# ScalarE root for the token norms, the first key projection in halves, the keys' transposes moved up, 18 warming matmuls, two loads on another queue

## The diff under test

- The reciprocal root of the four token tiles becomes a Sqrt on ScalarE (one for the context, one for the own tokens) and a reciprocal on VectorE. All of VectorE's work on the tokens is put ahead of its work on keys_t, and both context tiles of keys_t go to ScalarE.
- The first context projection is done in two halves of 128 columns, each with the wait for its own tile, behind both transposes of the own tokens.
- The four transposes of keys_t move from behind the third context projection to ahead of the second; the first latent projection goes to sim1 instead of u_bank.
- 18 warming matmuls instead of 29 ahead of the transposes, and 2 new ones between the transposes of the context and those of the own tokens.
- The small tensors and the first pair's weights are loaded by ScalarE's queue; the last two pairs' weights come as two loads instead of one.
- The scaling of the first queries goes from VectorE to ScalarE, and Tanh on ScalarE goes behind the first latent keys.

```diff
-WARM_LOADS, WARM_NORM, WARM_TURNED = 29, 3, 3
+WARM_LOADS, WARM_KEYS, WARM_NORM, WARM_TURNED = 18, 2, 3, 3
...
-        key_banks = [(k_bank, u_bank), (l_bank, l_bank), (k_bank, l_bank), (k_bank, l_bank)]
+        key_banks = [(k_bank, sim[1]), (l_bank, l_bank), (k_bank, l_bank), (k_bank, l_bank)]
...
-            sp.dma_start(small[:], small_in).then_inc(ld_small, 16)
-            sp.dma_start(qk[:, 0, KEY:TURNED], qk_in[:, 0]).then_inc(ld_qk_first, 16)
             sp.dma_start(rope[:], rope_in).then_inc(ld_rope, 16)
-            sp.dma_start(qk[:, 1, KEY:TURNED], qk_in[:, 1]).then_inc(ld_qk_second, 16)
-            sp.dma_start(qk[:, 2:NP, KEY:TURNED], qk_in[:, 2:NP]).then_inc(ld_qk_rest, 16)
+            for p in range(1, NP):
+                sp.dma_start(qk[p][:, KEY:TURNED], qk_in[:, p]).then_inc(ld_qk[p], 16)
...
+                if p:
+                    T.matmul(key_banks[p][0][:, 0:S], qk[p][:, KEY, :], keys_t[:, CONTEXT], start=True, stop=True).then_inc(kc_ok, 1)
+                    return
+                for t in range(QT):
+                    pe.wait_ge(ctx_t_ok, t + 1)
+                    last = T.matmul(key_banks[p][0][:, tile(t)], qk[p][:, KEY, :], keys_t[:, tile(t)], start=True, stop=True)
+                last.then_inc(kc_ok, 1)
...
-            pe.wait_ge(norm_ok[1], 1)
-            T.transpose(l_bank[:, 0:P], normed[:, OWN, :], ident).then_inc(lat_tr, 1)
-            pe.wait_ge(ld_qk_first, 16)
-            pe.wait_ge(ctx_t_ok, QT)
+            keep_warm(WARM_KEYS)
+            for t, turned in enumerate((l_bank, y_bank)):
+                pe.wait_ge(norm_ok[1], t + 1)
+                T.transpose(turned[:, 0:P], normed[:, OWN + t, :], ident).then_inc(lat_tr, 1)
             project_context(0)
-            pe.wait_ge(norm_ok[1], QT)
-            T.transpose(y_bank[:, 0:P], normed[:, OWN + 1, :], ident).then_inc(lat_tr, 1)
             pe.wait_ge(lat_t_ok, 1)
             project_queries(0)
             pe.wait_ge(lat_t_ok, QT)
             project_latents(0)
+            for kt in range(KT):
+                last = T.transpose(u_bank[:, tile(kt)], keys_t[:, tile(kt)], ident)
+            last.then_inc(keys_tok_tr, 1)
             project_context(1)
             project_queries(1)
             scores(0)
             project_latents(1)
-            pe.wait_ge(ld_qk_rest, 16)
             project_queries(2)
             project_context(2)
-            for kt in range(KT):
-                last = T.transpose(u_bank[:, tile(kt)], keys_t[:, tile(kt)], ident)
-            last.then_inc(keys_tok_tr, 1)
             project_latents(2)
...
+            act.dma_start(small[:], small_in).then_inc(ld_small, 16)
+            act.dma_start(qk[0][:, KEY:TURNED], qk_in[:, 0]).then_inc(ld_qk[0], 16)
+            act.wait_ge(eps_ok, 2)
+            A.activation(eps_std[:], eps[:], ACT.Sqrt)
+            for part, scale in enumerate((1.0, 1.0 + EPS)):
+                ts = slice(part * QT, (part + 1) * QT)
+                act.wait_ge(moments_ok[part], QT)
+                A.activation(std[:, ts], mv[:, ts, 1], ACT.Sqrt, scale=scale, bias=eps[:, part:part + 1]).then_inc(std_ok[part], 1)
             act.wait_ge(ld_small, 16)
-            A.activation(tanh_gates[:], gates, ACT.Tanh).then_inc(gates_ok, 1)
-            act.wait_ge(ctx_tr, QT)
-            A.activation(keys_t[:, tile(1)], trp[1][:, 0:P], ACT.Identity, scale=affine_x[:, 0:1], bias=affine_x[:, 1:2]).then_inc(ctx_t_ok, 1)
+            for t in range(QT):
+                act.wait_ge(ctx_tr, t + 1)
+                A.activation(keys_t[:, tile(t)], trp[t][:, 0:P], ACT.Identity, scale=affine_x[:, 0:1], bias=affine_x[:, 1:2]).then_inc(ctx_t_ok, 1)
+            query_scale(0)
             act.wait_ge(kl_ok, 1)
             A.activation(k_latents[:, 0], key_banks[0][1][:, 0:S], ACT.Copy).then_inc(lat_ok[0], 1)
+            A.activation(tanh_gates[:], gates, ACT.Tanh).then_inc(gates_ok, 1)
             softmax_exp(0)
...
             dve.wait_ge(ld_ctx, 16)
             for t in range(QT):
-                ctx(V.bn_stats(bn6[:, t, :], tokens[:, t, :]))
...
+                token_stats(t)
+            token_moments(0)
             dve.wait_ge(ld_x, 16)
...
+            for t in range(QT, KT):
+                token_stats(t)
+            token_rstd(0)
+            token_moments(1)
+            norm(0)
+            token_rstd(1)
+            norm(1)
...
-            for t in range(QT):
-                norm(t, ctx)
-                root_step(ROOT_STEPS - BEHIND + t, *lat_root)
-            root_step(ROOT_STEPS - 1, *lat_root)
             dve.wait_ge(ld_small, 16)
-            dve.wait_ge(ctx_tr, 1)
-            V.tensor_scalar(keys_t[:, tile(0)], trp[0][:, 0:P], affine_x[:, 0:1], affine_x[:, 1:2], ALU.mult, ALU.add).then_inc(ctx_t_ok, 1)
-            for t in range(QT, KT):
-                norm(t, lat)
             for t, turned in enumerate((l_bank, y_bank)):
                 dve.wait_ge(lat_tr, t + 1)
...
             rope_products(0)
-            query_scale(0)
             rope_products(1)
```

More of the change, by code:

```diff
@@ L83, in flamingo_kernel @@
         rope = sb("rope", [P, 2, S])
-        qk = sb("qk", [P, NP, 3, P])
+        qk_tile = sb("qk", [P, NP, 3, P])
+        qk = [qk_tile[:, p] for p in range(NP)]
         wvo_raw = sb("wvo_raw", [P, NP, 2, D])
@@ L91, in flamingo_kernel @@
         mv = sb("mv", [P, KT, 2])
-        var = sb("var", [P, KT])
-        root_t = sb("root_t", [P, KT])
-        root_q = sb("root_q", [P, 2, KT])
+        eps = sb("eps", [P, 2])
+        eps_std = sb("eps_std", [P, 2])
+        std = sb("std", [P, KT])
         rstd = sb("rstd", [P, KT])
@@ L158, in flamingo_kernel @@
         vo_banks = (u_bank, y_bank)
-        key_banks = [(k_bank, u_bank), (l_bank, l_bank), (k_bank, l_bank), (k_bank, l_bank)]
+        key_banks = [(k_bank, sim[1]), (l_bank, l_bank), (k_bank, l_bank), (k_bank, l_bank)]
         query_banks = [trp[0][:, 0:2 * P], y_bank[:, 0:2 * P], y_bank[:, 2 * P:], trp[1][:, 0:2 * P]]
         ld_ctx, ld_x, ld_small, ld_rope, ld_wvo, ld_b2 = (sem(f"ld_{n}") for n in ("ctx", "x", "small", "rope", "wvo", "b2"))
-        ld_qk_first, ld_qk_second, ld_qk_rest = sem("ld_qk_first"), sem("ld_qk_second"), sem("ld_qk_rest")
+        ld_qk = [sem(f"ld_qk{p}") for p in range(NP)]
         ones_ok = sem("ones_ok")
@@ L167, in flamingo_kernel @@
         ld_w12 = [sem(f"ld_w12_{e}") for e in range(E)]
-        ctx_step = sem("ctx_step")
-        lat_step = sem("lat_step")
+        eps_ok = sem("eps_ok")
+        stats_ok = [sem("ctx_stats_ok"), sem("lat_stats_ok")]
+        moments_ok = [sem("ctx_moments_ok"), sem("lat_moments_ok")]
+        std_ok = [sem("ctx_std_ok"), sem("lat_std_ok")]
+        rstd_ok = [sem("ctx_rstd_ok"), sem("lat_rstd_ok")]
         norm_ok = [sem("norm_ctx_ok"), sem("norm_lat_ok")]
@@ L262, in project_context @@
             def project_context(p):
-                if p == 1:
-                    pe.wait_ge(ld_qk_second, 16)
-                elif p:
+                pe.wait_ge(ld_qk[p], 16)
+                if p > 1:
                     pe.wait_ge(rope_mul, 1 if p == 2 else p)
-                T.matmul(key_banks[p][0][:, 0:S], qk[:, p, KEY, :], keys_t[:, CONTEXT], start=True, stop=True).then_inc(kc_ok, 1)
+                if p:
[5 more added lines that the diff above has]
+                last.then_inc(kc_ok, 1)
             def project_latents(p):
@@ L276, in project_latents @@
                     pe.wait_ge(lat_ok[p - 1], 1)
-                T.matmul(key_banks[p][1][:, 0:S], qk[:, p, KEY, :], keys_t[:, LATENTS], start=True, stop=True).then_inc(kl_ok, 1)
+                T.matmul(key_banks[p][1][:, 0:S], qk[p][:, KEY, :], keys_t[:, LATENTS], start=True, stop=True).then_inc(kl_ok, 1)
             def project_queries(p):
@@ L281, in project_queries @@
                 for v, w in enumerate((QUERY, TURNED)):
-                    last = T.matmul(query_banks[p][:, tile(v)], qk[:, p, w, :], keys_t[:, tile(OWN)], start=True, stop=True)
+                    last = T.matmul(query_banks[p][:, tile(v)], qk[p][:, w, :], keys_t[:, tile(OWN)], start=True, stop=True)
                 last.then_inc(q_mm, 1)
@@ L472, in value_output, with query_scale @@
                              ACT.Copy, scale=tanh_gates[:, 0:1]).then_inc(vo_ok[c], 1)
+            def query_scale(p):
+                act.wait_ge(q_mm, 3 if p == 1 else p + 1)
+                A.activation(queries[:, p], query_banks[p].rearrange("p (v q) -> p v q", v=2), ACT.Copy, scale=SCALE).then_inc(q_ok[p], 1)
             def softmax_exp(h):
@@ L496, in relu @@
                                  ACT.Relu, bias=b1[:, e * HT + t:e * HT + t + 1]).then_inc(relu_ok, 1)
+            act.dma_start(small[:], small_in).then_inc(ld_small, 16)
[6 more added lines that the diff above has]
+                A.activation(std[:, ts], mv[:, ts, 1], ACT.Sqrt, scale=scale, bias=eps[:, part:part + 1]).then_inc(std_ok[part], 1)
             act.wait_ge(ld_small, 16)
```

(45 more changed lines are left out.)

## The program it belongs to

```python
xn = layer_norm(x, gamma_x, beta_x)          # x here: the context, 256 tokens
ln = layer_norm(latents, gamma_l, beta_l)    # latents: _layernorm(x), 256 tokens
q = (ln @ Wq) * scale
k = concat(rope(xn @ Wk), ln @ Wk)           # 8 heads of 64
v = concat(xn @ Wv, ln @ Wv)
x = x + tanh(g_xattn) * (softmax(q @ k.T) @ v @ Wo)
x = x + tanh(g_ffn) * moe(_layernorm(x))     # 8 experts, 128 -> 512 -> 128, top 2 of 8
```

## Baseline

| what | value |
|---|---|
| median of 3 runs | 54.42 us (54.23 to 54.86) |
| the profiled execution's own time | 54.08 us |
| its span on the slowest core (core 6) | 52.4 us |
| spans of cores 0 to 7 | 51.7, 51.9, 51.9, 52.1, 51.7, 51.7, 52.4, 51.6 us |
| mean granted TensorE clock of a core | 1.000, core 5 0.998 |
| PE busy | 48.0 us (92%) in 373 instructions |
| DVE busy | 33.5 us (64%) |
| ACT busy | 25.8 us (49%) |
| POOL busy | 7.3 us (14%) |

### One profiled run, no edit

The page is one execution under the profiler, slowest core; times in us unless marked ns, Lnnn a source line. Parts: engine busy times, 40 slices in busy tenths (PEclk is TensorE's granted clock), DMA queues, the critical chain, the costliest instruction groups (busy, mean ns, idle before and its releaser), DMA issues.

```text
span 52.4 us, 1064 instructions; the slowest of 8 cores (51.6 to 52.4 us)
## 1 busy us (share of the span) xinstructions
PE 48.0 (92%) x373; PEld 42.5 (81%) x373; DVE 33.5 (64%) x114; ACT 25.8 (49%) x75; POOL 7.3 (14%) x15
## 2 busy tenths in 40 slices
PE   1999958999999999999899999999999999999910
PEld 1777636886989888879799998879999999999900
DVE  0079947854989877499595761985799875104530
ACT  3501030200894298799895633020089999577000
POOL 4100440700000000000000000000000039981000
PEclk9999999999999999999999999999999999999999
DMA  0495999989999899993000000000000000000001
GB/s 0 139 162 77 295 235 272 241 266 354 344 363 347 254 347 310 394 316 135 0 0 0 0 0 19 0 0 0 0 0 0 0 0 0 0 0 0 13 0 50
DMA packets 2725, 6.46 MB, mean 123 GB/s; under 512 B 416, under 2 KB 1312, under 8 KB 2720
## 3 DMA queue, kind: packets, MB, share of 16 engines
q1 hardware_dynamic: 2720, 6.39, 41.0%
HBM read 6.32 MB, written 0.07 MB: 122 GB/s over the span
## 4 chain that ended last, share of the span: by engine, by line
PE 85%; DVE 9%; issue 1%; POOL 0%; POOLq 0%
PE sim L345 13%; PE sim L359 8%; PE trp L359 7%; PE trp L306 5%; PE l_bank L373 5%; PE k_bank L373 5%; DVE neg_max L555 5%; PE sim L294 4%; PE y_bank L373 3%; PE l_bank L277 3%; PE k_bank L269 3%; PE sim L298 3%; PE sim L296 2%; DVE pt_lo L565 2%; PE y_bank L340 2%; PE trp L282 2%
## 5 line engine op out<-in xcount | busy, mean ns | idle before, releaser
L345 PE MATMUL sim<-warm 128*128 128x256 bf16 x35 | 7.0, 383 | 1.0 <-POOL warm L788 1.0
L345 PEld LDWEIGHTS sim<-warm 128*128 128x128 bf16 x35 | 4.7, 138 | 2.7 <-POOL warm L788 1.0
L476 ACT ACTIVATE probs<-sim,neg_max 128x512 f32<-128x512 f32 x6 | 4.1, 684 | 4.8 <-DVE neg_max L555 4.8
L804 POOL TENSOR_TENSOR b_parts<-b,r_w 128x1024 f32<-128x1024 f32 x1 | 1.9, 1896 | 32.3 <-DVE r_w L768 32.3
L565 DVE TENSOR_TENSOR pt_lo<-trp,pt_hi 128x512 fp32r<-128x512 f32 x8 | 5.4, 686 | 1.1 <-ACT pt_hi L481 1.0
L555 DVE TENSOR_REDUCE neg_max<-sim 128x1 f32<-128x512 f32 x6 | 3.9, 684 | 2.3 <-PE sim L298 2.3
L495 ACT ACTIVATE hidden<-up_scaled,small 128x128 f32<-128x128 f32 x12 | 3.7, 388 | 3.2 <-DVE up_scaled L706 3.2
L481 ACT ACTIVATE pt_hi<-trp 128x512 fp32r<-128x512 f32 x8 | 4.7, 596 | 0.7 <-PE trp L306 0.6
L306 PE MATMUL trp<-ident,probs 128*128 128x128 f32 x32 | 4.7, 275 | 0.2 <-DVE pt_lo L565 0.2
L306 PEld LDWEIGHTS trp<-ident,probs 128*128 128x128 f32 x32 | 3.7, 141 | 0.9 <-issue 0.7
L495 ACT ACTIVATE hidden<-trp,small 128x128 f32<-128x128 f32 x12 | 3.4, 363 | 1.3 <-PE k_bank L373 0.6
(11 more groups left out here) (171 smaller groups left out, 111.3 us busy)
## 6 DMA issues: line engine op xcount, KB each, us to landing
w<-in_w SPq DMA_DIRECT2D x8, 512.0 KB, 11.9
wvo_raw<-in_wvo SPq DMA_DIRECT2D x1, 512.0 KB, 6.9
b<-in_b SPq DMA_DIRECT2D x1, 512.0 KB, 15.6
tokens<-in_tokens SPq DMA_DIRECT2D x2, 128.0 KB, 2.2
qk<-in_qk SPq DMA_DIRECT2D x2, 128.0 KB, 3.7
rope<-in_rope SPq DMA_DIRECT2D x1, 256.0 KB, 4.3
qk<-in_qk SPq DMA_DIRECT2D x1, 256.0 KB, 5.8
out_x<-y_acc SPq DMA_DIRECT2D x1, 64.0 KB, 1.6
```

What stands on the lines that cost most here:

```text
L345: T.matmul(sim[0][:, tile(0, 2)].rearrange("p (t q) -> p t q", q=P), warm[:], warm[:].rearrange("p (t q) -> p t q", t=1).broadcast_to([P, ...
L476: A.activation(probs[:, h % 4, :], score_banks[h][:], ACT.Exp, bias=neg_max[:, h:h + 1], accum_out=sums[:, h:h + 1]).then_inc(exp_ok, 1)
```

## Expected

Up to the first scores a serial start (warming matmuls, late own-token norm) was taken as the bound. Savings of 2.0 us plus up to 0.4 us, less 0.6 us for the clock, gave a gain near 1.6 us: 52.8 us, range 51.9 to 54.0 us.

## Timing with the edit

Change in run time: +2.9%.

The changed kernel took 56.05 us (median of 5 executions, 55.82 to 56.93) beside 54.51 us for the kernel before in the same comparison: 1.029 times the time before, with a 95% interval of 1.021 to 1.037. It is slower by about 1.5 us. The profiled execution took 56.40 us with a span of 53.5 us on core 4.

What follows compares the result with a forecast made beforehand.

Steps and rivals of the forecast that it cites:

- TensorE is free near 4.8 us: At the start: dropping 18 of 29 warming matmuls, 3.75 of 6.04 us, frees TensorE near 4.8 us.
- The first context norm at 4.7 us, the own tokens' at 5.6 us: Token norms, with root on ScalarE and reciprocal on VectorE: own tokens normed 2.1 us ahead of 7.73 us.
- The first scores near 9.0 us: End of the start: first scores begin near 9.0 us instead of 11.00 us, 2.0 us earlier.
- Late cores at half rate, 0.5 to 1.5 us on the slowest core, of which I take 0.6 us: Projections: late cores may run at half rate until 8 to 10 us; 0.6 us was subtracted from the gain.
- The keys' transposes in the start, where TensorE waits anyway for the rope products, give up to 0.4 us more: Moving the keys' transposes, 0.44 us of the chain at 14.01 us, into the start saves up to 0.4 us.
- A reload of ScalarE's table delays the first softmax: ScalarE's table reload for Tanh and Exp delays the first softmax; part of the slower case of 54.8 us.
- The strongest way to the other side: Lower rate into pair two's dense scores doubles 2.4 us of chain, plus table reload: 54.8 us; slower by over 1%: 0.06.

## Looking back

### Why the prediction was wrong

The prediction was 52.8 us (51.9 to 54.0 us), faster by 1.6 us; the kernel took 56.05 us against 54.51 us, slower by 1.5 us.

The main cause is that the change starves TensorE in the microseconds in which it must stay busy to get and to keep its full clock. With 18 warming matmuls it is done at 5.0 us, and with the tokens landing late it has nothing to do until 6.2 to 6.5 us on the worst cores. Three of the four cores with such a late start (0, 4 and 6) then run projections at 1.2 GHz; core 1, with the same wait, does not. On the slowest core, core 4, the transposes started 1.05 us later than on the best core, and the way from there to the first scores took 1.58 us more at the lower rate; the first scores started at 12.07 us instead of 9.44 us, and 10.93 us on the slowest core before. The forecast had 9.0 us, and the 3.07 us between are 0.44 us that even the best core needed more, 1.05 us of late start and 1.58 us of lower rate. Restoring the 29 warming matmuls alone brought the changed kernel to 54.58 us (two executions at 54.0 us, two at 55.2 us), with no fall of the clock on any core, and cutting them to 18 in the kernel before, nothing else touched, brought that from 54.64 to 56.75 us.

Step by step:

- "TensorE is free near 4.8 us": right, it was 4.5 to 5.1 us. But being free was counted as a gain, and it is the loss.
- "The first context norm at 4.7 us, the own tokens' at 5.6 us": right for the root itself. With the two loads back behind the tokens they start at 4.3 to 4.6 and 5.1 to 5.4 us. In the changed kernel they start at 4.9 to 6.0 and 5.7 to 6.8 us, because the tokens land 3.5 us after their issue instead of 2.2 us. The move of two loads to ScalarE's queue was in the diff and had no term in the sum: this is the step that failed first. Made alone in the kernel before, it took 54.64 to 56.76 us; undone alone in the changed kernel, it brought 56.05 to 54.71 us. On core 4 of the changed kernel the context's root was ready at 4.92 us and its reciprocal ran at 5.66 us, behind VectorE's wait for the own tokens. That the transfers hinder each other is read from the landing times; the move also let the rope tables be issued 0.93 us sooner (1.69 instead of 2.62 us), and a second queue and sooner traffic were not told apart. The Trainium skill, "DMA: Bandwidth & Descriptors", section "Queues, rings and completion order", has each DMA engine take turns between its queues; the trace agrees in that the tokens, first in their own queue, land later once a second queue is filled, which by itself does not show turn-taking.
- "The first scores near 9.0 us": 9.44 us at best, on a core whose tokens came in time and whose clock held. That core ended at 50.8 us, 0.8 us ahead of the best before and 1.6 us ahead of the slowest. The forecast gain exists there.
- "Late cores at half rate, 0.5 to 1.5 us on the slowest core, of which I take 0.6 us": half of the mechanism was right, and the size was the second step that failed. The lower rate cost 1.58 us on the slowest core, where the sum had taken 0.6 us off. The prediction thought only of cores whose clock had not yet risen; the trace shows two of these (0 and 6, first scores at 11.12 and 11.62 us). The slowest core was of another kind, which the prediction did not have: it had risen and fell back to 0.50. In five executions 11 of 40 cores show such a fall, against 7 of 160 in twenty executions of the kernel before. With eight cores and the slowest one setting the time, the price had to be taken from the upper end, not from the middle.
- The fewer warming matmuls and the moved loads were in the same change, and they share a gap that no term of the sum held. The late tokens turned a gap behind the warming matmuls of at most 0.48 us into one of 1.1 to 1.4 us on six of the eight cores. With the loads back alone and 18 warming matmuls the kernel took 54.71 us, and half of the executions still had a core fall, behind a wait of 1.61 us for the first pair's weights in the one that was traced. With 29 warming matmuls and the loads back it took 54.11 us, 0.4 us better than before by the ratio of 0.993.
- "The keys' transposes in the start, where TensorE waits anyway for the rope products, give up to 0.4 us more": not found, and there was no such wait: in the kernel before TensorE works from 8.04 us to the first scores without a gap in the chain. The transposes now take 0.44 us of the chain ahead of the first scores, and the way behind them is 41.4 us instead of 41.5 us. On the best core the chain there runs through 1.27 us of two score maxima and VectorE's copy of the latent keys (0.34 us) before TensorE goes on, where before it was TensorE's own work, the transposes among it, without a gap: what they left free became a wait.
- "A reload of ScalarE's table delays the first softmax": it did not. The load took 1.28 us, from 10.39 to 11.67 us on the slowest core, and ScalarE later waited 2.50 us for the first maximum.
- The strongest way to the other side, late cores at the lower rate into the scores of the second pair, named the clock as the danger and gave 54.8 us; the chance of 0.06 was far too low for a mechanism whose first half, a core still at the lower rate after 4 us of work, stood in the trace of the kernel before: 7 warming matmuls between 4 and 5 us on the slowest core, 12 on another.

What stays open: the time of a run lies 1.7 to 2.2 us above its longest span before and 1.8 to 2.9 us in the changed kernel, which no view here splits further. In the two profiled executions the spans differ by 1.1 us (53.5 and 52.4 us) and the times by 2.3 us (56.40 and 54.08 us). Not tried was the changed kernel with the context's reciprocal ahead of the wait for the own tokens, and which of the two moved loads hinders the tokens more was not tried.

### What to carry to other kernels

Count the filler matmuls as part of the critical resource: before any are removed, compare the time at which TensorE would run dry with the latest time, over all cores, at which real work arrives, and keep filling until then. When a load moves to another queue, price the loads that were ahead of it too, since the first ones are no longer alone. And a start that is bound by several things at once gives back only the distance to the next one: here norms that were ready 1.1 us earlier were worth 0.4 us at most, because the warming up itself set the pace.

### What the runs showed of the hardware

- What TensorE did before the clock fell to 0.50: in the changed kernel it waited 1.43 us and was then busy for 0.58 us of the microsecond from 6 to 7 us (core 4, 0.50 from 8.2 us); in the kernel before with the loads moved it waited 1.08 and 0.62 us (core 0); in the kernel before with 18 warming matmuls 0.93 and 0.57 us (core 5). The fall shows later, when TensorE is busy again. It does not follow the length of the wait: core 2 of the changed kernel waited 1.42 us and core 3 of the kernel before with the loads moved 2.17 us, and both kept a clock of 1.00.
- The time at which the rate first rises differs from core to core: the 29 warming matmuls of the kernel before took 4.62 us on core 5 and 6.04 us on core 6 of one execution.
- A core that has not yet risen is recorded with a granted clock of 1.00. The row of the granted clock shows falls; that a core is still at the lower rate must be read from the pace of its matmuls, 0.85 us for a group that takes 0.43 us at the full rate.
- With a load of 31 KB and one of 128 KB moved to a second queue, and those behind them issued sooner, two loads of 128 KB took 3.5 us instead of 2.2 us to land (3.6 us when the kernel before had only this edit, 2.3 and 2.4 us when it was undone in the changed kernel), though they were issued at the same moments as before.
